# Edge loop of a graph transformer: the k + e and v + e additions of a step pair as one VectorE instruction

**Profile.** One profiled execution on the slowest core, in us unless ns is written; L12 is line 12 of the kernel. 1 busy time (PEld: TensorE's weight loads), 2 busy tenths in 40 slices (PEclk: granted clock), 3 DMA queues, 4 the chain that ended last, 5 costly groups with the idle time before them and its releaser, 6 DMA issues. The chain is left out here.

```text
span 4495.5 us, 104456 instructions
## 1 busy us (share of the span) xinstructions
PE 4164.4 (93%) x19602; PEld 3440.8 (77%) x19603; DVE 3740.8 (83%) x8477; ACT 2965.4 (66%) x10420; POOL 2772.7 (62%) x2804
## 2 busy tenths in 40 slices
PE   7989999999999999979899999999999999469993
PEld 4558888888888888846688888888888887359993
DVE  6549999999999999945599999999999999755443
ACT  1217788888888888831177887887887888535331
POOL 1028777777777777600277777777777776244465
PEclk9989999999999999989999999999999999679997
DMA  4548777777777777635687777777777776342344
GB/s 134 155 147 236 221 227 224 216 222 223 216 222 221 220 225 224 185 114 166 183 237 219 223 224 213 226 222 213 220 223 213 226 224 185 128 149 88 105 141 122
DMA packets 577385, 874.84 MB, mean 195 GB/s; under 512 B 110389, under 2 KB 442229, under 8 KB 576598
## 3 DMA queue, kind: packets, MB, share of 16 engines
q0 software_dynamic: 150656, 488.11, 37.0%
q1 hardware_dynamic: 383536, 331.31, 25.4%
q10 hardware_dynamic: 42534, 48.33, 3.4%
HBM read 782.54 MB, written 84.87 MB: 193 GB/s over the span
## 5 line engine op out<-in xcount | busy, mean ns | idle before, releaser
L958 POOL DMA_INDIRECT edge_kv<-kvD,edge_ix x1760 | 1743.0, 990 | 730.6 <-issue 452.3
L1005 ACT ACTIVATE edge_w<-edge_vj,edge_ex 128x64 f32<-128x64 f32 x7040 | 1857.7, 335 | 371.0 <-PE edge_pa L1046 363.5
L1023 PE MATMUL edge_ps<-edge_We,edge_ea 112*128 112x256 f32 x7040 | 1837.6, 383 | 47.7 <-DMA edge_ea<-ea_t_dram 19.3
L1023 PEld LDWEIGHTS edge_ps<-edge_We,edge_ea 112*128 112x128 f32 x7040 | 1323.8, 190 | 289.6 <-issue 54.7
L1046 PE MATMUL edge_pa<-edge_w,edge_oh 128*128 128x260 f32 x3520 | 1092.4, 393 | 57.7 <-DVE acc L1080 31.4
L1027 PE MATMUL edge_ps<-acc,edge_oht 128*128 x3520 | 1056.0, 381 | 0.3 <-ACT edge_oht L973 0.2
L1080 DVE TENSOR_TENSOR acc<-acc,edge_pa 128x260 f32 x1760 | 727.7, 413 | 102.7 <-PE edge_pa L1046 58.4
L1046 PEld LDWEIGHTS edge_pa<-edge_w,edge_oh 128*128 128x128 f32 x3520 | 632.9, 190 | 222.6 <-issue 77.6
L1027 PEld LDWEIGHTS edge_ps<-acc,edge_oht 128*128 128x128 f32 x3520 | 673.8, 192 | 95.8 <-issue 1.7
L1126 DVE TENSOR_TENSOR edge_kj<-edge_kv,edge_ps 128x512 f32<-128x512 f32 x880 | 597.3, 679 | 46.3 <-DMA edge_kv<-kvD,edge_ix 20.0
L1158 DVE TENSOR_TENSOR edge_prod<-edge_kj,edge_ps 128x512 f32<-128x512 f32 x880 | 596.3, 678 | 0.0
(11 more groups left out here) (268 smaller groups left out, 3858.7 us busy)
## 6 DMA issues: line engine op xcount, KB each, us to landing
edge_ea<-ea_t_dram SPq DMA_DIRECT2D x1760, 112.0 KB
edge_kb<-relD SPq DMA_DIRECT2D x178, 160.0 KB
edge_kv<-kvD,edge_ix POOLq DMA_INDIRECT x1760, 4.5
ffn_xr<-xsD SPq DMA_DIRECT2D x112, 128.0 KB, 2.1
ysD<-ffn_yo SPq DMA_DIRECT2D x112, 128.0 KB, 2.1
kvD<-open_kvs ACTq DMA_DIRECT2D x49, 256.0 KB, 2.3
kvD<-mid_kvs ACTq DMA_DIRECT2D x49, 256.0 KB, 2.4
edge_pen<-penD SPq DMA_DIRECT2D x352, 32.0 KB
```

The source lines that it names most:

```text
L958: nc.gpsimd.indirect_dma_start(out=kv[:, j % HT, :], out_offset=None, in_=g.kvD, in_offset=bass.IndirectOffsetOnAxis(ap=ix[:, h, j % HT:j ...
L1005: nc.scalar.activation(w[:, j % 4, h * CA:h * CA + C], vj[:, slot, h * C:(h + 1) * C], ACT.Copy, scale=ex[:, x, h, k:k + 1])
L1023: nc.tensor.matmul(ps[:, j % 4, 0:D], ea[:, j % HT, k, :], We[:, k, :], start=(k == 0), stop=(k == 1))
```

**Starting point.**

| what | value |
|---|---|
| median of 3 runs | 4500.24 us |
| profiled execution, its own time | 4497.21 us |
| its span | 4495.5 us |
| TensorE matmul busy | 4164.4 us (93%) |
| VectorE busy | 3740.8 us (83%) |
| ScalarE busy | 2965.4 us (66%) |
| GpSimd busy | 2772.7 us (62%) |
| of 1000 to 1400 us (first graph layer): TensorE busy | 392.45 us |
| of the same 400 us: VectorE busy | 388.71 us |
| k + e additions (L1126), 880 instructions | 597.3 us, 679 ns each |
| v + e additions (L1138), 880 instructions | 594.8 us, 676 ns each |

**Reference program.**

```python
q = (x @ Wq + bq).reshape(n, H, C)      # k and v likewise
e = (edge_attr @ We).reshape(-1, H, C)
kj = k[src] + e
vj = v[src] + e
logits = jnp.einsum('ehc,ehc->eh', q[dst], kj) / np.sqrt(C)
m = segment_max(logits, dst)
ex = jnp.exp(logits - m[dst])
denom = segment_sum(ex, dst)
agg = segment_sum(vj * (ex / (denom[dst] + 1e-16))[:, :, None], dst)
out = agg.reshape(n, H * C) + x @ Ws + bs
```

**Patch.** The buffers for k + e (two pairs) and v + e (a ring of 40 steps) become one buffer. One instruction of 1024 elements per partition reads the gathered k and v of both steps, reads e twice through a broadcast, and writes the k halves and the v halves to their two places. It stands where the k + e addition stood; the v + e addition, which in the fourth and the sixth pair of a chunk (q == 3, q == 5) stood between two steps of the chain of small instructions, is gone from there. The product with q[dst] waits on the joined instruction's semaphore.

```diff
-        kj = st.sb("kj", [P, 2, 2, D])
-        vj = st.sb("vj", [P, RV, D])
+        kvj = st.sb("kvj", [P, 4 + RV, D])
+        vj = kvj[:, 4:4 + RV, :]
...
+            def both_of(row, slot):
+                at = kvj[:, row:row + 2, :]
+                part, pair, el = at.ap
+                return bass.AP(at.tensor, at.offset, [part, pair, [(4 + slot - row) * D, 2], el])
...
                         dve.wait_ge(s_pe, c * T + j + 2)
-                        nc.vector.tensor_tensor(kj[:, q % 2, :, :], kv[:, both, 0:D], e, ALU.add).then_inc(s_kj, 1)
+                        need(dve, s_w, c * T + j - (RV - 2))
+                        nc.vector.tensor_tensor(both_of(2 * (q % 2), p * T + j), kv[:, both, :].rearrange("p t (b d) -> p t b d", b=2),
+                                                e.unsqueeze(2).to_broadcast([P, 2, 2, D]), ALU.add).then_inc(s_vj, 1)
...
-                    if main(c):
-                        need(dve, s_w, c * T + j - (RV - 2))
-                        nc.vector.tensor_tensor(vj[:, p * T + j:p * T + j + 2, :], kv[:, both, D:2 * D], e, ALU.add).then_inc(s_vj, 1)
...
-                        dve.wait_ge(s_kj, c * HT + q + 1)
-                        nc.vector.tensor_tensor(prod[:, q % 2, :, :], kj[:, q % 2, :, :], ps[:, bank, D:2 * D], ALU.mult).then_inc(s_prod, 1)
+                        dve.wait_ge(s_vj, c * HT + q + 1)
+                        nc.vector.tensor_tensor(prod[:, q % 2, :, :], kvj[:, 2 * (q % 2):2 * (q % 2) + 2, :], ps[:, bank, D:2 * D], ALU.mult).then_inc(s_prod, 1)
```

More of the change, by code:

```diff
@@ L864, in edges @@
         s_pen = [st.sem(f"s_pen{h}") for h in range(2)]
-        s_we, s_np, s_far, s_oht, s_ix, s_step, s_spare, s_zero, s_none, s_pe, s_kj, s_vj, s_prod, s_red = (
-            st.sem(n) for n in ("s_we", "s_np", "s_far", "s_oht", "s_ix", "s_step", "s_spare", "s_zero", "s_none", "s_pe", "s_kj", "s_vj", "s_prod", "s_red"))
+        s_we, s_np, s_far, s_oht, s_ix, s_step, s_spare, s_zero, s_none, s_pe, s_vj, s_prod, s_red = (
+            st.sem(n) for n in ("s_we", "s_np", "s_far", "s_oht", "s_ix", "s_step", "s_spare", "s_zero", "s_none", "s_pe", "s_vj", "s_prod", "s_red"))
         s_oh, s_w, s_ape, s_acc, s_init = (st.sem(n) for n in ("s_oh", "s_w", "s_ape", "s_acc", "s_init"))
```

**Forecast.** VectorE and TensorE, both nearly full, were taken to bound the edge loops. Per chunk -0.7 + 0.54 + 0.3 = +0.14 us, about 12 us over 88 chunks, put at +14: 4514 us, range 4468 to 4545 us.

**After the run.** The edit cost 0.6% of the run time.

The changed kernel takes 4527.05 us (median; 4524.84 to 4530.73), the kernel before 4500.46 us in the same comparison (4496.16 to 4504.76). The ratio is 1.006, 95% interval [1.0049, 1.0071]: slower by 0.6%, or 27 us. The profiled execution has a span of 4531.7 us.

The account below looks back on a forecast made before the run.

Parts of the forecast that it names:

- Engines nearly in balance, TensorE waits for the node addition: Edge loops: VectorE and TensorE both nearly full, 388.71 and 392.45 of 400 us; TensorE waits now and then for node-sum additions.
- Joining saves a fixed part of 0.07 us per pair: Every pair: the joined instruction takes 1.13 us instead of 1.20, saving 0.7 us per chunk, 60 us over 88 chunks.
- Two uncovered gaps in the chain of small instructions, 0.27 us each: Fourth and sixth pair: without the v + e addition VectorE idles between small instructions, losing 0.54 us per chunk.
- The load of the block numbers, 0.3 to 0.5 us more per chunk: Sixth pair: the load begins only when the gap ends, adding 0.3 to 0.5 us before the node addition.
- Part of the saving falls on slack, time in which VectorE waits anyway: Plain pairs: VectorE's saving is partly lost on slack; with delays TensorE can't recover, this raised about 12 us to +14.
- The forecast of +14 us: Whole kernel: slower by 14 us, at 4514 us; slower by over 0.2% was given chance 0.48.
- The strongest way to the other side: Register loads and gaps overlap with the longer joined instruction; about 4475 us. Faster by over 0.2% was given 0.33.

**Why the prediction was right in its direction, and what it mis-sized.**

The main cause of the loss is the place that the v + e addition left, not the joined instruction. In the sixth pair of each chunk it ran between two small instructions of the chain, the min-subtract (writes edge_dl) and the mask product (reads edge_dl), and while it ran, VectorE's queue loaded the block numbers for the node addition (L1080). The load comes behind the mask product, which waits for the min-subtract. In both kernels it starts 0.1 us after the min-subtract's end, at 1014.8 us before and at 1022.0 us after, and takes 0.54 us, and the node addition starts 0.98 us after the min-subtract's end. Before, 0.23 us of this time were idle, after the change 0.75 us. Moving the v + e addition up without joining anything cost 54 us by itself (4552.99 us). Leaving all pairs joined but putting the load ahead of that wait took the kernel to 4478.89 us, 48 us below the changed kernel's 4527.05 us.

- **Engines nearly in balance, TensorE waits for the node addition.** Right. That wait grew from 31.4 to 71.9 us.
- **Joining saves a fixed part of 0.07 us per pair.** Right in size: in a plain pair, one without work of the chain, the time from the start of the first addition to the node addition was 1.19 us (1017.54 to 1018.73) and is 1.13 us (1024.71 to 1025.84), so 0.06 us, or 53 us for 880 pairs. The Trainium skill, Vector Engine (DVE) Microarchitecture Reference, section "5.2 Measured stream behaviour on trn2", gives 1.0417 ns per column and about 75 ns per instruction; the trace agrees, with 0.60 us for 512 elements and 1.13 us for 1024, which makes 1.04 ns and 0.07 us.
- **Two uncovered gaps in the chain of small instructions, 0.27 us each.** This term was mis-sized, too large. From the start of the min-subtract to its follower in the sixth pair it went from 0.12 to 0.24 us, and from the second scan to its follower in the fourth pair from 0.09 to 0.20 us: 0.12 and 0.11 us, together 20 us in 88 chunks instead of 48 us. The gap of 0.19 us was read at the node addition behind the rescaling of the node sums; behind these small tiles it is 0.03 us.
- **The load of the block numbers, 0.3 to 0.5 us more per chunk.** Right, and this is the term that decides: the issue idle grew from 22.1 to 62.2 us, so by 0.46 us per chunk. The sum used its lower end, 0.3.
- **Part of the saving falls on slack, time in which VectorE waits anyway.** Named, but given only 2 us. VectorE's idle before the first addition of a pair grew from 46.3 to 70.2 us, by 24 us, and of the 70.2 us 58.3 are spent waiting for TensorE.

With the measured sizes the sum is -53 + 20 + 40 + 24 = +31 us on VectorE, against the measured +27 us of the medians and +36 us between the two profiled spans. The profile of VectorE gives the same account without these estimates: 37 us less busy, 43 us more idle before the node addition, 24 us more before the first addition of a pair and 6 us more at the two places in the chain, +36 us in all. The forecast of +14 us had the right sign and terms, but that it came so close is in part luck: the gap (28 us too much) and the load with the slack (some 36 us too little) nearly cancelled. The measured 4527 us lie within the stated 4468 to 4545 us.

The strongest way to the other side, that the load would hide behind the longer joined instruction, did not happen by itself, as the wait stands between them. It did happen once the load was written ahead of the wait. Even then joining was worth nothing: the kernel before with the same move took 4473.90 us, 5 us less than the joined one. In the sixth pair the joined kernel with the move needs 1.85 us from the first addition to the node addition (1010.70 to 1012.55), the other 1.68 us (1009.72 to 1011.40). VectorE is busy 24 us less in the joined one (3710.3 against 3734.4 us), but stands idle 22 us more before the first addition of a pair (71.4 against 49.8 us; the wait for TensorE in it is 62.7 against 25.5 us), and 6 us more at the two places in the chain.

So what joining is worth depends on the rest. It was 26 us with the v + e addition moved up and the load in VectorE's way (4552.99 against 4527.05 us), 10 us against the kernel before with nine pairs of ten joined and the sixth left as it was (4489.33 us), and nothing with the load out of the way. In the last case the place of the v + e addition differs too, so its share and that of TensorE's pace are argued from the idle times and not separated: neither nine joined pairs nor two adjacent additions were run with the load moved ahead.

**What to carry to other kernels.**

Before a long instruction is moved or merged away, look at what its queue did while it ran: a register load or an address that stands behind a wait is covered only by what the engine runs after that wait is over. Put such a load ahead of the wait, where it needs nothing that the wait guards; here that alone took 26 us off the kernel before. A saving of fixed instruction cost pays only in those stretches where the engine is the late one. Of the some 53 us here, 26 us arrived at best, so look for the idle time of the engine itself in plain and in loaded steps apart.

**What was not expected of the hardware.**

- VectorE's queue did not work on the load while an instruction ahead of the load was held by a semaphore. What held it was the semaphore and not the busy engine: in the kernel before, the load started at 1014.8 us, 0.1 us after the min-subtract's end, while the v + e addition was running and before the mask product ahead of it in the queue had started (1015.21). The time from the min-subtract's end to the node addition was 0.98, 0.98 and 0.97 us in three kernels whose instructions between them differed, and 0.31 us in the joined kernel where the load stood ahead of the waiting instruction.
- The load itself, of two block numbers into registers of VectorE's queue, took 0.54 us in the median and never less than 0.52 us. The Trainium skill, DMA: Bandwidth & Descriptors, section "Latency and other measured facts", puts the floor of a tensor load at about 600 ns; the trace does not agree, as this load is shorter, and the same kind of load in TensorE's queue took 0.30 us:

```profile
L108 DVEq TENSOR_LOAD <-tab x880: 519/536/783, 364.0 to 3852.0; - x176
L108 PEldq TENSOR_LOAD <-tab x1760: 295/302/495, 305.4 to 3811.0; - x196
```

- Waiting for the instruction just before cost very different idle times: 0.03 us behind the min-subtract (one element per partition) and behind the second scan (20 elements), but 0.19 us between the rescaling of the node sums and the node addition behind it, both of 260 elements. In the second case the trace shows two register and semaphore instructions of VectorE's queue in the gap, of 0.04 and 0.02 us, at 1023.8 and 1023.9 us; the rescaling starts at 1023.32 and takes 0.41 us, the node addition starts at 1023.93 us. Whether they or the size make the difference was not tried.
